# First layer's shared expert for six of eight blocks, taken out of the passes and put beside routing and scatter

## Chip, cores and metric

One core of a Trainium2 chip runs the whole program. The metric is the device time of one execution in microseconds (us), as the median of several runs. A core has five engines that run side by side and meet at semaphores: TensorE (PE in the rows, its weight loads PEld), VectorE (DVE), ScalarE (ACT), GpSimd (POOL) and SyncE (SP), which issues most DMAs.

## What is computed

Two transformer layers on x of 8 x 512 tokens with 256 channels, float32. The change touches the feed-forward half of the first layer only. Cut to what matters:

```python
x = x + _L0_attn_ref(_layernorm(x), ...)          # time mixing, k, v, r, a scan over time, norm, Wo
x = x + _L0_ffn_ref(_layernorm(x), Wg, W1, W2, Ws1, Ws2)

def _L0_ffn_ref(x, Wg, W1, W2, Ws1, Ws2):
    xf = x.reshape(-1, D)
    scores = softmax(xf @ Wg.T)                   # 16 experts
    wk, idx = top_k(scores, 2)
    cw = sum(one_hot(idx, E) * wk[..., None], axis=1)
    h = _gated_mlp_act(einsum('td,edh->teh', xf, W1))
    z = einsum('te,teh,ehd->td', cw, h, W2)       # routed experts
    ys = _gated_mlp_act(xf @ Ws1) @ Ws2           # shared expert: 256 -> 2*256, u * silu(g), 256 -> 256
    return z + ys
```

## The kernel before

The 4096 tokens are cut into NBLK = 8 blocks of 64 time steps of all 8 sequences, 512 tokens a block. The first phase runs over the blocks in ten software-pipelined passes (`stages`): pass j does part a1 of block j (norm, time mixing, projections k, v, r, the scan), part a2 of block j-1 (norm of the mixing output, output projection, sum into X) and part b of block j-2 (second norm, router logits, shared expert). Pass 0 does a1 alone and pass 1 lacks part b; passes 2 to 6 are one hardware loop, pass 7 has no next block to prepare, pass 8 has a2 and b, pass 9 only b. The order of work on each engine is written out by hand in a function `first_layer` per engine; engines execute it in order and wait on semaphores, whose counts the `Tally` objects keep (`at(i, k)`: k events of pass i have happened).

On TensorE a full pass is: `turn` of the normed rows of block j (8 transposes, L1047), the mean matmuls (L1079), `turn` of block j-2's rows, the variance matmuls (L1088), the logits (L1100), `shared_hidden(.., 0)` (L1066, the first 128 of u and of g, 8 records of 512 columns), `mix_project` 0 (L1055), `shared_hidden(.., 1)`, `mix_project` 1, the attention output (L1118), `mix_project` 2 and the shared down projection (L1129). ScalarE copies turned rows out of PSUM (`columns`, L1603), does the silu (`shared_silu`, L1608), and keeps the normed rows of every block in HN0 (L1646), from where they are later scattered. VectorE multiplies silu with u (`shared_gated`, L2186), makes k*v when projection 1 has come (L2230), runs the scan (L2234), the next block's norm, adds sums into X (`added`, L2190 and L2192), and its products at L2257 and L2258 release the next pass's first turn.

After the passes comes the routing: on VectorE the top-8 search, the masks, and, after ScalarE's exponentials (L1651, L1652) and TensorE's two rank matmul pairs (L1138), the scan over counts (L2293) and the positions. When they are there, POOL scatters the 4096 kept rows of HN0, each to two places, to expert tiles in DRAM with 64 indirect DMAs (L944). SP reads the tiles back only when all 64 have landed (L644), and then the loop over 80 expert tiles begins with the turn of the first (L1151). All later stages (gather, the second layer's recurrence, its attention and its experts) don't take part in the change, except that the second layer's first counts of two semaphores are moved.

The program's order is fixed by hand, there is no planner. The lines that matter most:

```python
def shared_hidden(j, n):
    for g in range(2):
        for h in range(KC):
            last = nc.tensor.matmul(PS[:, 6 + g, :], lhsT=ws1[:, h, g * C + n * P:...], rhs=XFB[:, h, :], ...)
    last.then_inc(ug_ready.sem, 1)
```

Of the kernel before, what the change touches and what calls it, by code (L numbers as in the profile page):

```python
# [102 lines left out]
def two_layers(nc, a, out, scratch):  # L103
    ctx = ExitStack()
    with ctx:
# [132 lines left out]
        xnb = part(NT, C)  # L238
        Hh = part(SH, COLS)
        statsb, mvb, sdb, rsb = part(NT, 6), part(NT, 2), part(NT), part(NT)  # L240
        cut[0] = free
# [41 lines left out]
        def again(t, per, before):  # L283

            return Tally(t.sem, per, t.unit, t.start + before * t.unit)
# [249 lines left out]
        h2_kept = again(hn_kept, 1, NBLK)  # L535
        h2_turned = again(turnedb, 1, NBLK)
        ht2_ready = again(xTb_ready, 2, 2 * NBLK)
        lg_ready = again(logits_ready, 1, NBLK)
# [487 lines left out]
        def _(pe):  # L1026
# [35 lines left out]

            def shared_hidden(j, n):
                for g in range(2):
                    for h in range(KC):
                        last = nc.tensor.matmul(PS[:, 6 + g, :], lhsT=ws1[:, h, g * C + n * P:g * C + n * P + P],  # L1066
                                                rhs=XFB[:, h, :], start=h == 0, stop=h == KC - 1)
                last.then_inc(ug_ready.sem, 1)

            def first_layer(j, a1, a2, b, nxt):  # L1070
                j1, j2 = j - 1, j - 2
                if a1:
                    pe.wait_ge(o_ready.sem, o_ready.at(j, 0))
                    turn(j, norm0_ready, xn, 0, turned0)
# [7 lines left out]
                if b:  # L1082
                    pe.wait_ge(z_added.sem, z_added.at(j2, 0))
                    turn(j2, normb_ready, xnb, 6, turnedb)
# [6 lines left out]
                if b:  # L1091
                    if not a1:
                        pe.wait_ge(attn0_added.sem, attn0_added.at(j1, 0))
                    if not a2:
                        pe.wait_ge(attn0_added.sem, attn0_added.at(NBLK, 0))
                    pe.wait_ge(w_loaded, 16 * N_W)
                    pe.wait_ge(xTb_ready.sem, xTb_ready.at(j2, 2))
                    for i in range(NT):
                        for h in range(KC):
                            last = nc.tensor.matmul(PS[:, 4, i * E0:i * E0 + E0], lhsT=XFB[:, h, i * P:i * P + P],  # L1100
                                                    rhs=wgT[:, h, :], start=h == 0, stop=h == KC - 1)
                    last.then_inc(logits_ready.sem, 1)
                    shared_hidden(j2, 0)
                if a1:
                    mix_project(j, 0, 2)
                if b:
                    pe.wait_ge(h_ready.sem, h_ready.at(j2, 1))
                    shared_hidden(j2, 1)
                if a1:
# [12 lines left out]
                if a1:  # L1122
                    pe.wait_ge(k_kept.sem, k_kept.at(j, 2))
                    mix_project(j, 2, 2)
                if b:
                    pe.wait_ge(h_ready.sem, h_ready.at(j2, SH))
                    for i in range(NT):
                        for r in range(SH):
                            last = nc.tensor.matmul(PS[:, 6 + i // 2, (i % 2) * C:(i % 2) * C + C],  # L1129
                                                    lhsT=Hh[:, r, i * P:i * P + P], rhs=ws2[:, r, :],  # L1130
                                                    start=r == 0, stop=r == SH - 1)
                    last.then_inc(z_ready.sem, 1)
            stages(pe, first_layer)

# [5 lines left out]
            last.then_inc(ranks_ready, 1)  # L1140
            pe.wait_ge(pos_ready, 1)

            def expert0_of(q, u):
# [442 lines left out]
        def _(act):  # L1586
# [18 lines left out]

            def shared_silu(j, n):
                act.wait_ge(ug_ready.sem, ug_ready.at(j, n + 1))
                act.activation(Hh[:, n, :], PS[:, 7, :], ACT.Silu).then_inc(silu_ready.sem, 1)  # L1608

            def first_layer(j, a1, a2, b, nxt):  # L1610
                j1, j2 = j - 1, j - 2
                if b:
                    deviations(j2, statsb_ready, mvb, sdb, stdb_ready)
# [11 lines left out]
                if b:  # L1625
                    act.wait_ge(logits_ready.sem, logits_ready.at(j2, 1))
                    apart(act)
                    act.activation(LG0[:, bass.ds(j2 * NT, NT), :], PS[:, 4, 0:NT * E0]
                                   .rearrange("p (i e) -> p i e", i=NT), ACT.Copy).then_inc(logits_kept.sem, 1)
                    shared_silu(j2, 0)  # L1630
                if a1:
# [11 lines left out]
                if b:  # L1643
                    shared_silu(j2, 1)
                    apart(act)
                    act.activation(HN0[:, bass.ds(j2 * NT, NT), :], xnb, ACT.Copy).then_inc(hn_kept.sem, 1)  # L1646
# [4 lines left out]
            act.activation(EX0, EX0, ACT.Exp)  # L1651
            act.activation(WW0[:, 1, :], WW0[:, 1, :], ACT.Exp).then_inc(route_exp, 1)  # L1652

            def rows0_kept(q, u):
# [322 lines left out]
        def _(dve):  # L1977
# [205 lines left out]

            def shared_gated(j, n):
                dve.wait_ge(silu_ready.sem, silu_ready.at(j, n + 1))
                dve.tensor_tensor(Hh[:, n, :], Hh[:, n, :], PS[:, 6, :], ALU.mult).then_inc(h_ready.sem, 1)  # L2186

# [7 lines left out]
            def first_layer(j, a1, a2, b, nxt):  # L2195
                j1, j2 = j - 1, j - 2
                if b:
                    ln_rows(j2, stdb_ready, sdb, rsb, mvb, xnb, normb_ready)
# [25 lines left out]
                if b:  # L2224
                    shared_gated(j2, 0)
                if a1:
# [12 lines left out]
                if nxt:  # L2239
                    ln_stats(j + 1, stats, mv, stats0_ready)  # L2240
                if b:
                    shared_gated(j2, 1)
                if a1:
# [15 lines left out]
                if b:  # L2259
                    dve.wait_ge(z_ready.sem, z_ready.at(j2, 1))  # L2260
                    added(j2, 6, z_added)
                    dve.wait_ge(z_added.sem, z_added.at(j2, 1))
                steps.reset()
# [25 lines left out]
            steps.link(dve.tensor_tensor(WW0[:, 1, :], WW0[:, 1, :], WW0[:, 0, :], ALU.mult))  # L2289

            dve.wait_ge(ranks_ready, 1)
            for e in range(E0):
# [26 lines left out]
            steps.link(dve.tensor_copy(PI0[:, :, 0:NTOK], PF0))  # L2319
            dve.sem_inc(pos_ready, 1)  # L2320
            steps.reset()

# [364 lines left out]
```

## Time and profile before

| | us |
|---|---|
| median of 3 runs (lowest, highest) | 3230.01 (3229.96, 3230.68) |
| the profiled execution, its own time | 3217.81 |
| its span, first to last instruction | 3216.1 |
| busy in the span: TensorE, VectorE, ScalarE, POOL | 2382.7, 1498.8, 1270.0, 331.8 |
| mean granted TensorE clock (1.00 is 2.4 GHz, 0.50 is 1.2 GHz) | 0.889 |

The stage of the change is the first 540 us of the span: passes from 51.4 to 419.3, routing to 445.9, scatter to 528.3, then the expert tiles. A row of a timeline gives the start of a group of like instructions, how long it lasts, engine, line, operation, tile written and tiles read, count, and in brackets how long the engine stood idle before it and what ended that. TensorE records each float32 matmul of these stages as two.

### The profile page before, as it was taken

To read this page: it belongs to the slowest core of one execution; us is meant where nothing else is said; L and a number is where in the kernel's file an instruction comes from. 1 tells how busy PE (TensorE), PEld (TensorE's weight loads), DVE (VectorE), ACT (ScalarE), POOL (GpSimd) and SP (SyncE) were. 2 spreads that over 40 slices of the span, in tenths; PEclk is the share of its full clock that TensorE was granted. 3 is DMA by queue.
4 is the path that set the end of the run, shared out by engine and by line. 5 is a ranking of instruction groups with operands and counts; after the bars stand their busy time and mean duration, and the time that the engine had idled before them with its cause. 6 is when DMAs were issued, how large, how long until landed. Compare 5 with 4: busy or idle time off the path is not lost. (4 is left out here: it accounts for less than half of the span.)

```text
span 3216.1 us, 55934 instructions
## 1 busy us (share of the span) xinstructions
PE 2382.7 (74%) x19162; PEld 1274.4 (40%) x19163; DVE 1498.8 (47%) x3138; ACT 1270.0 (39%) x2404; POOL 331.8 (10%) x348
## 2 busy tenths in 40 slices
PE   2788822664768887879554768787887599999996
PEld 1444501443334444445332522222222555666653
DVE  2766630222377877778732236565654321111124
ACT  0233201221336766667562335464655412333320
POOL 0000034002211001110000210000000070000025
PEclk9889966998879988889786879999999599999998
DMA  8200012222564445644435552122220033111114
GB/s 226 75 0 0 0 46 90 86 85 72 170 139 118 91 91 124 140 96 100 99 69 174 155 138 57 53 63 53 63 56 12 10 119 122 46 44 44 46 57 135
DMA packets 301719, 270.39 MB, mean 84 GB/s; under 512 B 143696, under 2 KB 273888, under 8 KB 299488
## 3 DMA queue, kind: packets, MB, share of 16 engines
q1 hardware_dynamic: 288864, 233.25, 27.3%
q0 software_dynamic: 12672, 34.62, 3.8%
q8 instruction: 125, 2.05, 0.3%
q14 instruction: 58, 0.48, 0.0%
HBM read 145.44 MB, written 122.19 MB: 83 GB/s over the span
## 5 line engine op out<-in xcount | busy, mean ns | idle before, releaser
L2477 DVE TENSOR_REDUCE R<-PS 128x1 f32<-128x512 f32 x512 | 322.5, 684 | 167.6 <-PE PS L1383 161.2
L1877 ACT ACTIVATE R<-PS 128x512 f32<-128x512 f32 x512 | 276.4, 592 | 206.4 <-PE PS L1397 204.8
L1535 PE MATMUL PS<-EXP,R 128*128 x576 | 272.6, 596 | 0.0
L1383 PE MATMUL PS<-EXP 96*128 96x512 bf16 x512 | 192.6, 419 | 85.5 <-DVE R L2477 57.4
L2625 DVE TENSOR_TENSOR R<-R,PS 128x512 f32<-128x512 f32 x72 | 49.5, 687 | 369.2 <-PE PS L1535 369.2
L1700 ACT ACTIVATE EXP<-PS 32x512 f32<-32x512 f32 x256 | 150.5, 588 | 133.5 <-PE PS L1231 131.2
L1691 ACT ACTIVATE EXP<-PS 32x512 f32<-32x512 f32 x256 | 150.3, 587 | 95.0 <-PE PS L1210 92.7
L1397 PE MATMUL PS<-EXP 97*128 97x512 bf16 x512 | 159.8, 399 | 24.2 <-DMA EXP<-R 22.6
L1055 PE MATMUL PS<-EXP,WA 128*128 128x512 f32 x320 | 143.8, 598 | 3.9 <-DVE EXP L2208 3.9
L1383 PEld LDWEIGHTS PS<-EXP 96*128 96x128 bf16 x512 | 46.1, 99 | 253.9 <-DVE R L2477 188.2
L1406 PE MATMUL PS<-R,EXP 128*32 128x512 f32 x1024 | 143.2, 632 | 2.8 <-ACT R L1877 2.7
L1554 PE MATMUL PS<-EXP,R 128*128 x576 | 136.2, 379 | 0.8 <-ACT R L1949 0.8
L1554 PEld LDWEIGHTS PS<-EXP,R 128*128 128x128 f32 x576 | 109.4, 190 | 46.2 <-issue 35.0
L1535 PEld LDWEIGHTS PS<-EXP,R 128*128 128x128 f32 x576 | 98.9, 191 | 70.6 <-issue 70.4
L1174 PE MATMUL PS<-EXP,R 128*128 x320 | 91.9, 410 | 45.5 <-issue 44.4
L2326 DVE TENSOR_TENSOR R<-R,PS 128x128 f32<-128x128 f32 x80 | 23.0, 288 | 213.9 <-ACT R L1670 213.9
L1503 PE MATMUL PS<-R,WA 128*128 x256 | 114.3, 603 | 10.2 <-DVEq L2590 7.6
L1246 PE MATMUL PS<-R,EXP 32*32 32x512 f32 x1024 | 117.8, 600 | 5.3 <-ACT R L1726 5.3
L1231 PE MATMUL PS<-EXP 128*24 128x64 f32 x4096 | 79.1, 235 | 48.1 <-DMA EXP<-kp 22.4
L1202 PE MATMUL PS<-EXP 128*16 128x512 f32 x512 | 76.0, 656 | 51.4 <-DMA EXP<-u 48.7
L1020 POOL DMA_INDIRECT R<-ys,WA x64 | 62.6, 978 | 490.9 <-DMA ys<-R 457.3
L1231 PEld LDWEIGHTS PS<-EXP 128*24 128x24 f32 x4096 | 67.2, 112 | 108.4 <-issue 50.1
(333 smaller groups left out, 4184.0 us busy)
## 6 DMA issues: line engine op xcount, KB each, us to landing
EXP<-stack SPq DMA_DIRECT2D x384, 64.0 KB, 2.2
R<-xs SPq DMA_DIRECT2D x152, 128.0 KB, 2.0
ys<-R SPq DMA_DIRECT2D x152, 128.0 KB, 1.7
stack<-EXP SPq DMA_DIRECT2D x64, 192.0 KB, 2.7
xs<-WA SPq DMA_DIRECT2D x5, 2048.0 KB, 16.1
xs<-WA SPq DMA_DIRECT2D x4, 2304.0 KB, 17.3
qkv<-EXP SPq DMA_DIRECT2D x32, 256.0 KB, 4.2
R<-qkv SPq DMA_DIRECT2D x16, 512.0 KB, 8.6
```

Source lines behind the costliest of these rows:

```text
L1055: last = nc.tensor.matmul(PS[:, bank + d, :], lhsT=w[:, h, d * P:d * P + P], rhs=x[:, h, :], start=h == 0, stop=h == KC - 1)
L1231: last = nc.tensor.matmul(PS[32 * x:32 * x + DH + CH, 6, 64 * m:64 * m + 64], lhsT=ZK[:, g, b2, 4 * x + q, c4, :], rhs=DBD[:, 4 * m + x, : ...
L1246: last = nc.tensor.matmul(PS[rows, bank, :], lhsT=CD[rows, m, h, tap, :], rhs=PRE[rows, m, h, :, tap:tap + TB], start=tap == 0, stop=tap = ...
L1383: nc.tensor.matmul(PS[:, s % 2, :], lhsT=q[0:SROWS, 0, hh, qt * P:qt * P + P], rhs=q[0:SROWS, 1, hh, :], start=True, stop=True).then_inc(m ...
L1397: nc.tensor.matmul(PS[:, 3 + hh, :], lhsT=q[0:SROWS + 1, 1, hh, kt * P:kt * P + P], rhs=q[0:SROWS + 1, 0, hh, :], start=True, stop=True).t ...
L1406: last = nc.tensor.matmul(PS[32 * hh:32 * hh + 32, 7, :], lhsT=VA[n // 4][:, kt, 4 * (n % 4) + hh, :], rhs=PT[kt % 2][:, hh, :], start=kt ...
L1535: last = nc.tensor.matmul(PS[:, bank, :], lhsT=XST[u][:, h, :], rhs=w[:, bass.ds(e, 1), h, :].rearrange("p e n -> p (e n)"), start=h == 0, ...
L1554: last = nc.tensor.matmul(PS[:, 7, 0:C], lhsT=HTT[1 - u][:, r, :], rhs=ed_w[:, bass.ds(e, 1), r, :].rearrange("p e n -> p (e n)"), start=r ...
L1691: last = act.activation(DBD[rows, :, 16 * a:16 * a + 16], PS[rows, 5, :].rearrange("p (m v) -> p m v", v=DH), ACT.Copy)
L1700: last = act.activation(SBD[rows, :, 16 * x:16 * x + 16], PS[rows, 6, :].rearrange("p (m v) -> p m v", v=DH), ACT.Copy)
L1877: act.activation(PT[kt % 2][:, hh, :], PS[:, 3 + hh, :], ACT.Exp, scale=DH ** -0.5)\
L2477: dve.tensor_reduce(MXS[n % 2][:, s:s + 1], PS[:, s % 2, :], AX.X, ALU.max)\
```

## The change

In the first phase the shared expert is left out of passes 2 to 7. Passes 8 and 9 still do it, for their own blocks 6 and 7 (`sh`). The other six blocks (`LATER = NBLK - 2`) follow after the phase: TensorE turns a block's rows again, from HN0 (`turn_kept`), ScalarE copies them to XFB, and the same matmuls, silus, gatings and sums follow in other PSUM banks (hidden 6, 7 and 4, 5; output 0, 1; turned rows 2, 3). Block 0's turn and hidden groups stand ahead of the rank matmuls, its gatings ahead of VectorE's wait for the ranks, its copies behind ScalarE's exponentials; the rest of block 0 and blocks 1 to 5 stand between the positions and the expert tiles. Semaphore counts follow the new order (k2 counts the two early blocks as 0 and 1).

```diff
+        LATER = NBLK - 2
...
-        h2_turned = again(turnedb, 1, NBLK)
-        ht2_ready = again(xTb_ready, 2, 2 * NBLK)
+        h2_turned = again(turnedb, 1, NBLK + LATER)
+        ht2_ready = again(xTb_ready, 2, 2 * (NBLK + LATER))
...
+            def shared_out(j, bank):
+                pe.wait_ge(h_ready.sem, h_ready.at(j, SH))
+                for i in range(NT):
+                    for r in range(SH):
+                        last = nc.tensor.matmul(PS[:, bank + i // 2, (i % 2) * C:(i % 2) * C + C],
+                                                lhsT=Hh[:, r, i * P:i * P + P], rhs=ws2[:, r, :],
+                                                start=r == 0, stop=r == SH - 1)
+                last.then_inc(z_ready.sem, 1)
+
             def first_layer(j, a1, a2, b, nxt):
                 j1, j2 = j - 1, j - 2
+                sh = b and not a1
+                k2 = j2 - LATER
...
                 if b:
-                    pe.wait_ge(z_added.sem, z_added.at(j2, 0))
+                    if sh:
+                        pe.wait_ge(z_added.sem, z_added.at(k2, 0))
                     turn(j2, normb_ready, xnb, 6, turnedb)
...
-                    shared_hidden(j2, 0)
+                if sh:
+                    pe.wait_ge(xTb_ready.sem, xTb_ready.at(j2, 2))
+                    shared_hidden(k2, 0)
                 if a1:
                     mix_project(j, 0, 2)
-                if b:
-                    pe.wait_ge(h_ready.sem, h_ready.at(j2, 1))
-                    shared_hidden(j2, 1)
+                if sh:
+                    pe.wait_ge(h_ready.sem, h_ready.at(k2, 1))
+                    shared_hidden(k2, 1)
...
+                if sh:
+                    shared_out(k2, 6)
+            stages(pe, first_layer)
+
+            def turn_kept(j):
+
+                for h in range(KC):
                     for i in range(NT):
+                        last = nc.tensor.transpose(PS[:, 2 + h, i * P:i * P + P], HN0[:, NT * j + i, h * P:h * P + P],
+                                                   ident[:, :])
+                last.then_inc(turnedb.sem, 1)
+
+            def shared_later(j):
+
+                pe.wait_ge(xTb_ready.sem, xTb_ready.at(NBLK + j, 2))
+                shared_hidden(NBLK - LATER + j, 0)
+                shared_hidden(NBLK - LATER + j, 1, 4)
+            pe.wait_ge(hn_kept.sem, hn_kept.at(NBLK, 0))
+            pe.wait_ge(z_added.sem, z_added.at(NBLK - LATER, 0))
+            turn_kept(0)
+            shared_later(0)
 
             pe.wait_ge(d_iota, 2)
             pe.wait_ge(masks_ready, 1)
...
             pe.wait_ge(pos_ready, 1)
+            for j in range(LATER):
+                if j:
+                    shared_later(j)
+                    pe.wait_ge(z_added.sem, z_added.at(NBLK - LATER + j, 0))
+                if j + 1 < LATER:
+                    turn_kept(j + 1)
+                shared_out(NBLK - LATER + j, 0)
+            pe.wait_ge(z_added.sem, z_added.at(NBLK, 0))
...
             act.activation(WW0[:, 1, :], WW0[:, 1, :], ACT.Exp).then_inc(route_exp, 1)
+            for j in range(LATER):
+                columns(NBLK + j, turnedb, 2, lambda h: XFB[:, h, :].rearrange("p (b t) -> p b t", b=B), xTb_ready)
+                shared_silu(NBLK - LATER + j, 0)
+                shared_silu(NBLK - LATER + j, 1, 5)
...
+            for n in range(SH):
+                shared_gated(NBLK - LATER, n, 6 - 2 * n)
             dve.wait_ge(ranks_ready, 1)
...
             dve.sem_inc(pos_ready, 1)
+            steps.reset()
+            for j in range(LATER):
+                if j:
+                    for n in range(SH):
+                        shared_gated(NBLK - LATER + j, n, 6 - 2 * n)
+                dve.wait_ge(z_ready.sem, z_ready.at(NBLK - LATER + j, 1))
+                added(j, 0, z_added)
+            dve.wait_ge(z_added.sem, z_added.at(NBLK, 0))
             steps.reset()
```

On ScalarE and VectorE the silus, gatings and sums of `first_layer` are put under `sh` in the same way.

## Rows read from the trace of the kernel before

**Rows 1.** Windows: from:to, length, busy PE, PEld, DVE, ACT, POOL, clock, DMA, GB/s

```profile
77.60:109.40 31.80, 21.81 (x56) 11.45 (x56) 25.42 (x60) 7.35 (x12) 0.00 (x0) 0.82 0.64 224
109.40:155.20 45.80, 37.86 (x112) 21.84 (x112) 28.39 (x67) 14.29 (x21) 0.00 (x0) 0.86 0.00 0
445.90:528.30 82.40, 0.00 (x0) 0.00 (x0) 0.00 (x0) 0.00 (x0) 61.65 (x64) 0.50 0.29 102
...
560.00:640.00 80.00, 55.83 (x234) 35.52 (x234) 18.54 (x53) 18.77 (x78) 0.00 (x0) 1.00 0.28 85
```

**Rows 2.** Waits from 80 to 420 us: who waited, for whom, total, times, longest

```profile
DVE EXP L2230 <- PE PS L1055: 54.3, 7, 9.1
```

**Rows 3.** Timeline of TensorE in passes 1, 2 and 5

```profile
77.68 1.97 PE L1047 MATMUL PS<-ident,EXP 128*128 128x128 f32 x8 [8.25 <-DVE EXP L2258]
79.44 2.62 PE L1079 MATMUL PS<-EXP,mean_mat 128*128 128x512 f32 x4
...
109.54 1.96 PE L1047 MATMUL PS<-ident,EXP 128*128 128x128 f32 x8 [8.01 <-DVE EXP L2258]
111.30 3.62 PE L1079 MATMUL PS<-EXP,mean_mat 128*128 128x512 f32 x4
...
118.13 3.49 PE L1088 MATMUL PS<-EXP,mean_mat 128*128 128x512 f32 x4 [2.21 <-ACT EXP L1622]
...
123.34 3.68 PE L1066 MATMUL PS<-R,WA 128*128 128x512 f32 x8
126.86 3.60 PE L1055 MATMUL PS<-EXP,WA 128*128 128x512 f32 x8
...
244.05 1.88 PE L1079 MATMUL PS<-EXP,mean_mat 128*128 128x512 f32 x4
```

**Rows 4.** Timeline of VectorE in passes 1, 2, 6 and 7

```profile
94.76 1.28 DVE L2230 TENSOR_TENSOR EXP<-EXP,PS 128x512 f32<-128x512 f32 x2 [1.22 <-PE PS L1055]
...
108.72 0.68 DVE L2258 TENSOR_TENSOR EXP<-EXP,PS 128x512 f32<-128x512 f32 x1
...
137.36 1.28 DVE L2230 TENSOR_TENSOR EXP<-EXP,PS 128x512 f32<-128x512 f32 x2 [8.98 <-PE PS L1055]
...
327.90 0.68 DVE L2258 TENSOR_TENSOR EXP<-EXP,PS 128x512 f32<-128x512 f32 x1
...
352.88 1.28 DVE L2230 TENSOR_TENSOR EXP<-EXP,PS 128x512 f32<-128x512 f32 x2 [9.06 <-PE PS L1055]
...
358.23 0.69 DVE L2186 TENSOR_TENSOR R<-R,PS 128x512 f32<-128x512 f32 x1
...
364.15 0.68 DVE L2258 TENSOR_TENSOR EXP<-EXP,PS 128x512 f32<-128x512 f32 x1
```

**Rows 5.** Timelines of ScalarE, TensorE and VectorE, pass 9 and routing

```profile
397.57 1.08 ACT L1603 ACTIVATE R<-PS 128x512 f32<-128x512 f32 x2 [5.19 <-PE PS L1047]
...
427.88 0.21 ACT L1652 ACTIVATE WW<-WW 128x32 f32<-128x32 f32 x1
...
402.21 5.15 PE L1066 MATMUL PS<-R,WA 128*128 128x512 f32 x8
...
413.87 3.72 PE L1129 MATMUL PS<-WA,R 128*128 128x256 f32 x16 [1.41 <-DVE R L2186]
429.72 3.75 PE L1138 MATMUL PS<-EXP 128*128 128x512 f32 x4 [12.12 <-DVE EXP L2284]
...
433.58 2.01 DVE L2293 TENSOR_TENSOR_SCAN EXP<-EXP,PS 128x32 f32<-128x32 f32 x16 [2.81 <-PE PS L1138]
```

**Rows 6.** Timelines of POOL (scatter's first and last issue; a later gather) and TensorE

```profile
445.97 1.14 POOL L944 DMA_INDIRECT xs<-R,PI  x1 [25.72 <-DVEq L2320]
...
525.85 0.96 POOL L944 DMA_INDIRECT xs<-R,PI  x1 [0.30 <-issue]
...
926.73 1.38 POOL L964 DMA_INDIRECT WA<-ys,PIX  x1 [0.30 <-issue]
...
530.52 0.66 PE L1151 MATMUL PS<-ident,R 128*128 128x128 f32 x2 [97.05 <-DMA R<-xs]
```

More of the change, by code:

```diff
@@ L1061, in mix_project, with shared_hidden @@
                 project(bank, wT[:, m, :, :], XM[:, m, :, :]).then_inc(proj_ready.sem, 1)
-            def shared_hidden(j, n):
+            def shared_hidden(j, n, bank=6):
                 for g in range(2):
                     for h in range(KC):
-                        last = nc.tensor.matmul(PS[:, 6 + g, :], lhsT=ws1[:, h, g * C + n * P:g * C + n * P + P],
+                        last = nc.tensor.matmul(PS[:, bank + g, :], lhsT=ws1[:, h, g * C + n * P:g * C + n * P + P],
                                                 rhs=XFB[:, h, :], start=h == 0, stop=h == KC - 1)
                 last.then_inc(ug_ready.sem, 1)
+            def shared_out(j, bank):
[6 more added lines that the diff above has]
+                last.then_inc(z_ready.sem, 1)
             def first_layer(j, a1, a2, b, nxt):
                 j1, j2 = j - 1, j - 2
+                sh = b and not a1
+                k2 = j2 - LATER
                 if a1:
@@ L1124, in first_layer @@
                     mix_project(j, 2, 2)
-                if b:
-                    pe.wait_ge(h_ready.sem, h_ready.at(j2, SH))
-                    for i in range(NT):
[L1128 to L1133, printed above, removed]
+                if sh:
[3 more added lines that the diff above has]
+                for h in range(KC):
+                    for i in range(NT):
+                        last = nc.tensor.transpose(PS[:, 2 + h, i * P:i * P + P], HN0[:, NT * j + i, h * P:h * P + P],
[9 more added lines that the diff above has]
+            shared_later(0)
             pe.wait_ge(d_iota, 2)
@@ L1604, in columns, with shared_silu @@
                         .then_inc(done.sem, 1)
-            def shared_silu(j, n):
+            def shared_silu(j, n, bank=7):
                 act.wait_ge(ug_ready.sem, ug_ready.at(j, n + 1))
-                act.activation(Hh[:, n, :], PS[:, 7, :], ACT.Silu).then_inc(silu_ready.sem, 1)
+                act.activation(Hh[:, n, :], PS[:, bank, :], ACT.Silu).then_inc(silu_ready.sem, 1)
             def first_layer(j, a1, a2, b, nxt):
                 j1, j2 = j - 1, j - 2
+                sh = b and not a1
+                k2 = j2 - LATER
                 if b:
@@ L1629, in first_layer @@
                                    .rearrange("p (i e) -> p i e", i=NT), ACT.Copy).then_inc(logits_kept.sem, 1)
-                    shared_silu(j2, 0)
+                if sh:
+                    shared_silu(k2, 0)
                 if a1:
@@ L1643, in first_layer @@
                 if b:
-                    shared_silu(j2, 1)
+                    if sh:
+                        shared_silu(k2, 1)
                     apart(act)
@@ L2182, in input_normal, with shared_gated @@
                 steps.link(dve.tensor_tensor(MSQ[:, j, :], MSQ[:, j, :], rs[:, :], ALU.mult))
-            def shared_gated(j, n):
+            def shared_gated(j, n, bank=6):
                 dve.wait_ge(silu_ready.sem, silu_ready.at(j, n + 1))
-                dve.tensor_tensor(Hh[:, n, :], Hh[:, n, :], PS[:, 6, :], ALU.mult).then_inc(h_ready.sem, 1)
+                dve.tensor_tensor(Hh[:, n, :], Hh[:, n, :], PS[:, bank, :], ALU.mult).then_inc(h_ready.sem, 1)
             def added(j, bank, done):
@@ L2196, in first_layer @@
                 j1, j2 = j - 1, j - 2
+                sh = b and not a1
+                k2 = j2 - LATER
                 if b:
@@ L2223, in first_layer @@
                                                  in1=T2[:, 1, :], op0=ALU.mult, op1=ALU.mult).then_inc(y_scaled.sem, 1)
-                if b:
-                    shared_gated(j2, 0)
+                if sh:
+                    shared_gated(k2, 0)
                 if a1:
@@ L2240, in first_layer @@
                     ln_stats(j + 1, stats, mv, stats0_ready)
-                if b:
-                    shared_gated(j2, 1)
+                if sh:
+                    shared_gated(k2, 1)
                 if a1:
@@ L2258, in first_layer @@
                     dve.tensor_tensor(KV2[:, 1, :], KV[:, 1, :], PS[:, 3, :], ALU.mult).then_inc(o_ready.sem, 1)
-                if b:
-                    dve.wait_ge(z_ready.sem, z_ready.at(j2, 1))
+                if sh:
+                    dve.wait_ge(z_ready.sem, z_ready.at(k2, 1))
                     added(j2, 6, z_added)
-                    dve.wait_ge(z_added.sem, z_added.at(j2, 1))
+                    dve.wait_ge(z_added.sem, z_added.at(k2, 1))
                 steps.reset()
```

## The prediction

> **What bounds the kernel now.** I began with the windows of busy time, one stretch for each pass of the first phase [rows 1]. Pass 1 (77.6 to 109.4 us) has no shared expert and takes 31.8 us; pass 2, the first with all parts, takes 45.8 us, and TensorE is busy for 37.9 us of it, VectorE for 28.4. The reader should see in the third row that TensorE does nothing at all in the 82.4 us of the scatter, and in the fourth that a stage which keeps it 70% busy is granted a clock of 1.00. The table of waits comes next [rows 2]: VectorE's k*v product at line 2230 stood 54.3 us in 7 waits for the projections of line 1055, 9.1 us in the longest. So a full pass is set by TensorE's order of work up to that product, and by VectorE's chain from there to the end of the pass. TensorE's timeline [rows 3] shows why: after the logits come a shared-expert group (123.34 us), a projection (126.86), a second shared-expert group and the second projection, and VectorE starts its product at 137.36 [rows 4]. The two shared-expert groups in between delay the whole pass. What comes after the first layer's passes is serial: ranks, positions, 64 scatter issues on POOL, the first expert tile [rows 5, 6]. Time taken out of the passes therefore moves everything after them, if the work that is put in elsewhere stays covered.
>
> **Passes 2 to 6, the removed groups.** A pass is counted from the end of line 2258, which releases TensorE's next turn: 108.72 + 0.68 = 109.40 for pass 2, 327.90 + 0.68 = 328.58 for the end of pass 6 [rows 4]. That is 219.2 us for five passes, 43.8 each. Up to 123.34 us, 13.94 after its start, pass 2 is as it will be: nothing before that point is removed. From there the first projection takes the place of the shared group: 3.52 us to the next start (123.34 to 126.86) and 3.60 us for the second projection [rows 3], so the product starts 13.94 + 3.52 + 3.60 = 21.1 us into the pass instead of 27.96. The rest has a model in pass 1, which has no shared expert: from the product at 94.76 to the end of line 2258 at 109.40 is 14.64 us [rows 4], with the same scan, norms, attention sum and gate. The new pass is 21.1 + 14.64 = 35.7 us, and five of them save 5 x (43.84 - 35.74) = **40.5 us**. The down projection (3.72 us in the row of pass 9 [rows 5]), the silu, the two gatings and the sum go out of it too; they lie beside this path or behind its end, and so are not counted again.
>
> The new pass ends with TensorE idle for some 8 us, as passes 0 and 1 end now: 8.25 and 8.01 us, after which the turn takes 1.97 and 1.96 us, and the four mean matmuls 2.62 and 3.62 where they take 1.88 at full clock [rows 3]. I therefore keep the timing of pass 2, which starts after such a gap, in all five; the five passes of now start mostly after shorter gaps, so some of the removed work comes back as low clock. This is the largest uncertain term: a pass that starts like pass 1 is 1.0 us shorter.
>
> **Pass 7** has no next block. From the product at 352.88 to 364.15 + 0.68 = 364.83 it takes 11.95 us, of which the gating at 358.23 adds 0.6 [rows 4]. New: 21.1 + 11.35 = 32.45 against 364.83 - 328.58 = 36.25 us, **-3.8 us**.
>
> **Passes 8 and 9** keep a shared expert, for blocks 6 and 7, in the same order with the same banks. I take 0. The gap before pass 8 grows, so its mean matmuls may fall to the low clock: 3.62 - 1.88 = 1.7 us either way bounds it. The index k2 in the tallies adds no wait.
>
> **The routing** gets longer. TensorE now turns block 0 from the kept rows, waits for ScalarE's two copies of the result, and runs both shared groups of block 0 ahead of the rank matmuls. On ScalarE the copies are queued behind the exponentials, which end at 427.88 + 0.21 = 428.09; two copies take 1.08 [rows 5], so the groups start at 429.2, in this trace's times, about when the ranks start now (429.72). Coming from an idle stretch they take 5.15 us for the first (the group of pass 9, which began at low clock [rows 5]) and 3.60 for the second; then the rank matmuls at full clock, half of 3.75: 429.2 + 8.75 + 1.9 = 439.9, where VectorE's scan of the ranks starts at 433.58 now [rows 5]. VectorE has the two gatings ahead of that scan, ready 1.4 us after the second group (the wait in the row at 413.87 us holds a silu and a gating), so the ranks come last. **+6.4 us**, with 4.9 if all is at full clock (3.6 + 3.6 + 1.9) and 13.9 if all is at the low one (twice 7.24 + 3.75). All that is queued behind the scan, positions and scatter, moves by this.
>
> **Under the scatter.** From the positions on, VectorE, ScalarE and TensorE run the rest of the shared expert. POOL's first issue is at 445.97, its last at 525.85, TensorE's first turn of an expert tile at 530.52 [rows 6]: a cover of 84.6 us. TensorE first does a turn and a down projection, at low clock about 2.0 + 7.2 us; then five times two groups, the wait of 1.41 us (in which the next turn of about 1 us lies) and a down projection: 3.6 + 3.6 + 1.41 + 3.72 = 12.3 us. In all 9.2 + 61.7 + a sum of 1.4 = 72 us. It fits with some 12 us to spare, so I take 0. Without this cover it would cost all 72. No instruction is added to POOL, SP or any DMA queue; SP's reads of the rows wait for the scatter as before, and ScalarE's silu table load stands in TensorE's shadow. After such a pause the first tile finds TensorE cold, as now.
>
> The trace of before shows no scatter issue beside work on VectorE. The nearest row from below is the scatter itself, one issue each 1.27 us on average from the first to the last issue; from above a gather issued while VectorE ran through operands in SBUF took 1.38 us instead of 0.96 [rows 6]. I take no loss, since VectorE will be busy for only about 2.7 of each 12.3 us; the upper bound is that every one of its 22 operations there (10 gatings, 12 sums) holds POOL for its whole 0.69 us: 15.2 us. On this the Trainium skill ("SBUF — State Buffer", Who interferes with whom) has a rule against the change: GpSimd and VectorE share a port pair as an exclusive lock. By its conditions an operation with one input in PSUM and no two-port mode holds nothing, which would leave the sum as it is; where the lock is taken, the issuer waits for the whole operation, which is the third rival's mechanism. The gather row agrees that such a delay exists.
>
> **Sum.** -40.5 - 3.8 + 0 + 6.4 + 0 = **-37.9 us**. The profiled execution took 3217.81 us around its span of 3216.1, 0.4% under the median of 3230.01; nothing in the sum scales with that, so I subtract it from the median: **3192 us**. A measurement of this kernel can tell about 0.2%, 6.5 us, from no change.
>
> **Rivals.**
> 1. *The passes stay warm.* If the gap doesn't lower the clock, turn, mean and variance matmuls lose 0.98 + 1.74 + 1.61 us per pass [rows 3], in six passes 26 us: -64, 3166 us. Against it: both gaps of 8 us in the trace were followed by low clock. For it: pass 1 recovered sooner. Chance 0.12, taken as the case in which several passes do.
> 2. *The low clock lasts through both projections*, because TensorE is less busy. Each becomes 3.6 us longer: pass 42.9, saving 4.5 us in five; pass 7 becomes 39.65, 3.4 longer; routing +6.4: +5.3, 3235 us, no change that can be told. Against it: the group at 123.34 ran at full pace after pass 2's gap. Chance 0.03.
> 3. *VectorE holds POOL up during the scatter*: -37.9 + 15.2 = -22.7, 3207 us. Chance 0.10.
> 4. *The cover breaks: slower than before.* The place is TensorE's loop under the scatter. If the clock stays at the level of an idle engine (0.50 in that stretch now [rows 1]), a group is 7.24, the loop 9.2 + 5 x (7.24 + 7.24 + 1.41 + 7.24) + 1.4 = 126 us, 41.7 past the cover; with the cold routing -44.3 + 13.9 + 41.7 = +11.3, 3241 us. It begins to cost when a block takes over 14.8 us, and turns the sign with this routing near 20.9. Against it: stages with TensorE 70% busy run at 1.00 [rows 1], and this loop is busier. Chance 0.03.
>
> That the change doesn't do what it says can't well be: the loop over blocks drops the shared expert by its condition in the code.
>
> **The numbers.** Forecast 0.72. Rivals 1, 2, 3, 4: 0.12, 0.03, 0.10, 0.03. Range 3178 to 3208 us: the upper end takes in rival 3 and the cold routing (+7.5, 3200); the lower end takes in passes that start like pass 1 (-6) and a part of rival 1 (passes of which two are warm throughout, -9, to about 3178 with both). Left out are the rest of rival 1 and rivals 2 and 4, under 0.18. Faster by over 0.2%: 0.72 + 0.12 + 0.10 = 0.94; within 0.2%: 0.03; slower: 0.03.
>
> **What would show it.** Right: passes 2 to 6 of about 35.7 us with a TensorE gap near 8 us each; k*v 21 us into a pass; VectorE's rank scan some 12 us after the end of ScalarE's exponentials instead of 5.5; 64 scatter issues still 1.27 us apart; the last shared sum over 10 us ahead of the first expert tile. Wrong: projections at the low clock, issues spread apart, or an expert loop whose first turn waits for the sum of the shared expert instead of for the rows.

## The result and the profile after

The changed kernel takes 3153.1 us (median of 4 runs, 3145.07 to 3161.69), the kernel before 3230.35 in the same series (4 runs, 3229.96 to 3236.95). The ratio is 0.9765, with a 95% interval of 0.9734 to 0.9797: 77 us faster, where 38 were forecast, and outside the range. The profiled execution took 3145.07 us around a span of 3143.3, that of before 3217.81 around 3216.1, so the two traces differ by only 72.8 us. They are parted best at the first expert tile. In front of it the change was made; behind it not one line of the computation differs.

| | before | after | difference |
|---|---|---|---|
| span to the first expert tile [rows 6] | 530.52 | 484.08 | -46.4 |
| from there to the end | 2685.6 | 2659.2 | -26.4 |

**In front of the first tile.** TensorE's timeline of the changed kernel, passes 2 and 3, then the routing, the scatter and the first tile. Line 1048 turns a block, 1091 and 1101 are the mean and variance matmuls, 1056 the projections, 1067 and 1075 the shared expert's groups and down projections, 1165 the rank matmuls, 1186 the first turn of an expert tile:

```profile
111.20 1.97 PE L1048 MATMUL PS<-ident,EXP 128*128 128x128 f32 x8 [8.02 <-DVE EXP L2303]
112.96 2.40 PE L1091 MATMUL PS<-EXP,mean_mat 128*128 128x512 f32 x4
...
118.44 1.98 PE L1101 MATMUL PS<-EXP,mean_mat 128*128 128x512 f32 x4 [2.21 <-ACT EXP L1659]
...
121.96 7.11 PE L1056 MATMUL PS<-EXP,WA 128*128 128x512 f32 x16
...
144.10 1.97 PE L1048 MATMUL PS<-ident,EXP 128*128 128x128 f32 x8 [8.13 <-DVE EXP L2303]
145.86 3.01 PE L1091 MATMUL PS<-EXP,mean_mat 128*128 128x512 f32 x4
...
376.74 8.85 PE L1067 MATMUL PS<-R,WA 128*128 128x512 f32 x16 [8.88 <-ACT R L1638]
385.43 1.88 PE L1165 MATMUL PS<-EXP 128*128 128x512 f32 x4
...
462.59 3.69 PE L1075 MATMUL PS<-WA,R 128*128 128x256 f32 x16 [1.50 <-DVE R L2229]
484.08 0.66 PE L1186 MATMUL PS<-ident,R 128*128 128x128 f32 x2 [17.80 <-DMA R<-xs]
```

VectorE's timeline of the changed kernel: the ends of passes 1 and 2 (line 2303) with the k*v product of pass 2 between them (2275), the scan of the ranks (2340), and the last two sums of the shared expert (2233, 2235):

```profile
110.38 0.68 DVE L2303 TENSOR_TENSOR EXP<-EXP,PS 128x512 f32<-128x512 f32 x1
...
129.11 1.29 DVE L2275 TENSOR_TENSOR EXP<-EXP,PS 128x512 f32<-128x512 f32 x2 [2.28 <-PE PS L1056]
...
143.28 0.68 DVE L2303 TENSOR_TENSOR EXP<-EXP,PS 128x512 f32<-128x512 f32 x1
...
387.35 1.89 DVE L2340 TENSOR_TENSOR_SCAN EXP<-EXP,PS 128x32 f32<-128x32 f32 x16 [0.40 <-PE PS L1165]
...
466.43 0.69 DVE L2233 TENSOR_TENSOR X<-X,PS 128x512 f32<-128x512 f32 x1 [3.99 <-PE PS L1075]
467.04 0.68 DVE L2235 TENSOR_TENSOR X<-X,PS 128x512 f32<-128x512 f32 x1
```

POOL's timeline of the changed kernel, first and last issue of the scatter:

```profile
399.62 1.14 POOL L945 DMA_INDIRECT xs<-R,PI  x1 [31.74 <-DVEq L2367]
...
479.44 0.96 POOL L945 DMA_INDIRECT xs<-R,PI  x1 [0.30 <-issue]
```

Windows of the changed kernel (columns as in [rows 1]): passes 2 and 3, and the scatter:

```profile
111.10:144.00 32.90, 22.55 (x80) 13.59 (x80) 26.84 (x64) 7.96 (x15) 0.00 (x0) 0.91 0.00 1
144.00:177.50 33.50, 23.17 (x80) 13.79 (x80) 26.98 (x64) 7.96 (x15) 0.00 (x0) 0.86 0.00 0
399.60:482.00 82.40, 63.04 (x216) 39.16 (x215) 14.59 (x22) 11.40 (x20) 61.60 (x64) 0.89 0.29 102
```

Pass 2 runs from 111.06 to 143.96 us, 32.9 us where it took 45.8 [rows 1]. The product starts 18.05 us into it, where VectorE waits 2.28 us for the projections and not 8.98 [rows 4]. The scatter still takes 79.8 us for its 64 issues, 1.27 us apart, and TensorE, idle there before, is now busy for 63.04 of 82.4 us. The last shared sum ends at 467.72, some 16 us ahead of the first tile, which waits for the rows and not for a sum.

**Behind the first tile.** The trace of before wasn't read there for the prediction. The stretch between the same two matmuls, which takes in most of the second layer's attention, takes 431.0 us before and 419.8 after. In VectorE's attention loop (the loop over pairs before line 2512 of the kernel before; 329 instructions, with two steps back to its head) the difference has a place. VectorE's timeline of before around the first step back (line 2508 ends a turn of the loop, 2477 begins the next with its maxima):

```profile
2053.63 0.69 DVE L2508 TENSOR_TENSOR X<-X,PS 128x512 f32 x1 [1.04 <-PE PS L1462]
...
2056.85 0.69 DVE L2477 TENSOR_REDUCE R<-PS 128x1 f32<-128x512 f32 x1 [2.53 <-issue]
...
2059.10 2.69 DVE L2477 TENSOR_REDUCE R<-PS 128x1 f32<-128x512 f32 x4 [1.56 <-PE PS L1383]
```

TensorE's timeline of before at the same place, the score matmuls that wait for the maxima, and a pair of them a little later:

```profile
2057.60 0.61 PE L1383 MATMUL PS<-EXP 96*128 96x512 bf16 x1 [2.55 <-DVE R L2477]
...
2059.85 1.20 PE L1383 MATMUL PS<-EXP 96*128 96x512 bf16 x2 [1.65 <-DVE R L2477]
...
2061.70 1.06 PE L1383 MATMUL PS<-EXP 96*128 96x512 bf16 x2
...
2068.03 0.60 PE L1383 MATMUL PS<-EXP 96*128 96x512 bf16 x2
```

Windows of before, the 17 us from the first step back:

```profile
2053.00:2070.00 17.00, 11.57 (x36) 3.05 (x35) 9.46 (x15) 5.43 (x10) 0.00 (x0) 0.70 0.00 1
```

The same place of the changed kernel on VectorE (lines 2563 and 2532 there), on TensorE, and in the windows:

```profile
1993.18 0.69 DVE L2563 TENSOR_TENSOR X<-X,PS 128x512 f32 x1 [1.04 <-PE PS L1497]
1993.88 6.74 DVE L2532 TENSOR_REDUCE R<-PS 128x1 f32<-128x512 f32 x11
```

```profile
1995.23 0.39 PE L1418 MATMUL PS<-EXP 96*128 96x512 bf16 x1 [0.21 <-DVE R L2532]
```

```profile
1992.60:2009.60 17.00, 13.86 (x67) 3.93 (x66) 12.62 (x21) 10.16 (x21) 0.00 (x0) 1.00 0.08 23
```

Before, VectorE does nothing for 2.53 us at the head of the loop, with "issue" as the end of the wait: no other engine is late. TensorE waits 2.55 us for the first maximum and then for the second, and falls to the lower of its two levels, 1.2 GHz instead of 2.4: a pair of matmuls takes 1.06 to 1.20 us instead of 0.60, and the clock of the 17 us is 0.70 where it is 1.00 after. Between the last instruction of the loop and the next turn's first, the step back itself takes 2.75 and 2.72 us before, 0.23 and 0.22 after. The two steps are 5.0 of the 11 us; the rest goes with the low clock behind them.

What is VectorE waiting for? The DMA queues answer it. In the 5 us around the first step back (2053 to 2058 us before, 1992 to 1997 after), before moves two packets, both of the queue that loads the engines' instructions (q14), and after moves none. Before:

```profile
DMA packets 2, 0.02 MB, mean 3 GB/s; under 512 B 0, under 2 KB 0, under 8 KB 0
q14 instruction: 2, 0.02, 0.9%
```

After:

```profile
DMA packets 0, 0.00 MB, mean 0 GB/s; under 512 B 0, under 2 KB 0, under 8 KB 0
```

The first packet starts 0.98 us after the branch that steps back. By that time it is the loop's own code, loaded again; the experiments bear this out. What differs between the kernels? The change lengthens VectorE's program ahead of this loop. Counted in the built programs, the branch into the loop is instruction 1532 before and 1550 after.

### The profile page after: what moved, and what is told of

It is laid out like the page before. It is cut to its first block and busy times, and to the rows that moved or that the text cites. A ratio compares the mean times of both kernels' runs of the same rounds, so it can differ in the third digit from the quotient of the medians.

```text
span 3143.3 us, 56001 instructions
## 1 busy us (share of the span) xinstructions
PE 2378.1 (76%) x19210; PEld 1282.5 (41%) x19211; DVE 1498.8 (48%) x3138; ACT 1245.6 (40%) x2393; POOL 331.0 (11%) x348
## 5 line engine op out<-in xcount | busy, mean ns | idle before, releaser
L1418 PE MATMUL PS<-EXP 96*128 96x512 bf16 x512 | 185.0, 401 | 80.1 <-DVE R L2532 51.0
L1048 PE MATMUL PS<-ident,EXP 128*128 128x128 f32 x128 | 30.5, 417 | 152.5 <-DVE EXP L2056 95.6
L1997 ACT ACTIVATE R<-PS 128x256 f32<-128x256 f32 x72 | 27.6, 384 | 203.7 <-PE PS L1589 203.7
```

The lines of the kernel that those rows point to most:

```text
L1418: nc.tensor.matmul(PS[:, s % 2, :], lhsT=q[0:SROWS, 0, hh, qt * P:qt * P + P], rhs=q[0:SROWS, 1, hh, :], start=True, stop=True).then_inc(m ...
```

## The experiments

The kernels of one series share the runs of the kernel before. Its median is 3219.67 us (18 runs) beside the first four kernels; 3223.81 (11) beside the pads of 18 and 180, block 0 behind the positions and the added groups; and 3222.15 (15) beside the pads of 3 and 5 and the two with the filled gap.

**The two kernels again.** No edit.

> The kernel before, unchanged, for a second trace and for the spread. Theory 'chance': the stages behind the first expert tile, which the change doesn't touch, took 2685.6 us in the trace of before and 2659.2 in that of after; if that difference of 26 is what low-clock stretches of TensorE happen to do in one execution, this trace has some value between 2655 and 2690 for them, and a first expert tile at 530.5 us again. Theory 'systematic': the changed kernel really runs these stages faster, so this trace gives 2680 to 2700 again.

> The changed kernel, unchanged, for a second trace. Both theories: first expert tile at 484 us, give or take 4. 'Chance': stages behind it between 2655 and 2690 us, and a median nearer to 46 us under that of before than to 77. 'Systematic': 2655 to 2672 us for these stages, median again 70 to 80 us under before.

The kernel before: 3221.98 us, ratio 1.0012 [0.9995, 1.003]. The changed one: 3151.9 us (5 runs), 0.9786 [0.976, 0.9812], -68. The traces have the first tile at 531.4 and 485.4 us, and 2678.8 and 2666.2 us behind it. Both values behind the tile lie inside the range of 'chance', and 2678.8 a little under that of 'systematic', so these traces alone don't part the theories; the medians do, as -68 is nearer to -77 than to -46. So some of the first measurement's -77 was the kernel before on the high side of its spread (3230 of 4 runs against 3220 of 18), but -68 is still far more than the part in front of the first tile gives.

**The saved time given back ahead of the scatter's reads.** VectorE is given idle work, and SP's first read waits for it, so that everything behind starts as late as before:

```diff
 # SP
+            sp.wait_ge(const_ready, 2)
 # VectorE
+            dve.wait_ge(scattered, 16 * 2 * NTOK)
+            hold = SEL0[:, 0, :, :].rearrange("p g e -> p (g e)")
+            steps.link(dve.tensor_scalar(hold, hold, 0.0, 1.0, ALU.mult, ALU.add))
+            for _ in range(13):
+                steps.link(dve.reciprocal(hold, hold))
+            dve.sem_inc(const_ready, 1)
```

> The changed kernel with 13 reciprocals of 512 columns on VectorE (3.35 us each and a multiply, 44 to 46 us in all) between the last landed scatter and the first read of the scattered rows, so that the expert tiles begin at the moment at which they begin before. If the later gain is bound to that moment, the stages behind take what they take in before, and the median is that of before (3230, give or take 5). If it belongs to the changed program whenever it runs, the median is 3153 + 45 = 3198. If it is chance, the stages behind lie between 2655 and 2690 and the median between 3190 and 3225.

First tile at 531.4 us, 2662.3 behind it; 3200.19 us (7 runs), ratio 0.9935 [0.9911, 0.9959]. The first part is as late as in the kernel before, and 19.5 us are still gained. So the gain behind the first tile doesn't come from starting earlier; it belongs to the program. By the medians the moved work is 3200.2 - 3151.9 = 48 us of the 68.

**The moved shared expert left out.** Blocks 0 to 5 get no shared expert at all; VectorE sets the semaphores that it would have counted up:

```diff
-            turn_kept(0)
-            shared_later(0)
...
-            for n in range(SH):
-                shared_gated(NBLK - LATER, n, 6 - 2 * n)
...
+            for t in (turnedb, xTb_ready, ug_ready, silu_ready, h_ready, z_ready, z_added):
+                dve.sem_inc(t.sem, t.per * LATER)
```

> The changed kernel without the moved work: the shared expert of blocks 0 to 5 is left out altogether, its semaphore counts are added by hand. Theory: the part under the scatter is covered, and only block 0's groups ahead of the ranks are on the path, so the first expert tile comes 6 us earlier than in the changed kernel (478) and the median falls by 6. Rival, the moved work slows the scatter or the stages around it: more than 12 us. The scatter's 64 issues stay 1.27 us apart in both if VectorE doesn't hold POOL up.

First tile at 480.3 us, 5.1 earlier than in the second trace of the changed kernel (485.4). The routing itself, from VectorE's first search for maxima to its scan of the ranks, takes 13.9 us instead of 20.4, so 6.5 is what the lengthened routing costs; the passes took 1.3 us more in this execution. The work under the scatter costs nothing. But the time is 3158.25 us (5 runs), 0.9791 [0.9765, 0.9817]: no lower, with 2676.4 us behind the first tile. The trace shows why: this kernel, whose VectorE program is shorter (branch at 1526), has the slow step back again, as its timeline of VectorE at the loop's head shows:

```profile
2003.15 3.28 DVE L2513 TENSOR_REDUCE R<-PS 128x1 f32<-128x512 f32 x5 [2.53 <-issue]
```

**The place of VectorE's code moved alone.** The kernel before gets 18 one-column copies on VectorE behind the positions, as many instructions as the change adds; they write where nothing is read:

```diff
+            for k in range(18):
+                dve.tensor_copy(MX0[:, k // 8, k % 8:k % 8 + 1], zeros[:, k:k + 1])
```

> The kernel before with 18 copies of a single column on VectorE beside the scatter, into a tile that nothing reads any more; nothing else. VectorE's attention loop then begins at instruction 1550 of its program, as in the changed kernel, instead of 1532. Theory 'place of the code': the step back to the head of that loop costs 0.23 us instead of 2.75, twice, TensorE no longer waits 2.5 us for the first maximum and keeps its clock, and the stages behind the first expert tile fall to 2659 to 2670 us: median 12 to 22 us under before, with the first expert tile still at 531. Rival, the later gain comes from something else in the changed kernel: the step stays 2.75 us or the median stays within 4 us of before.

3203.4 us (6 runs), ratio 0.9937 [0.9919, 0.9956]: instructions that do nothing make the kernel 20 us faster. The step back takes 0.23 us, the same attention stretch 419.1, and the first tile stands at 533.0. Its timeline of VectorE at the first step:

```profile
2051.91 0.69 DVE L2510 TENSOR_TENSOR X<-X,PS 128x512 f32 x1 [1.04 <-PE PS L1462]
2052.61 6.74 DVE L2479 TENSOR_REDUCE R<-PS 128x1 f32<-128x512 f32 x11
```

The other way round, the changed kernel gets 180 such copies behind its last shared sum (`range(180)` in the same lines), which puts the branch at 1730.

> The changed kernel with 180 such copies on VectorE (some 11 us) behind its last shared sum, in the idle time ahead of the expert tiles; VectorE's attention loop then begins at instruction 1730. Theory 'place of the code', if what counts is how the loop of 329 instructions lies against pieces of 256: it lies in three pieces again (as from 1532 and 1526, not as from 1550 and 1566), the step back costs 2.7 us again, and the median rises by 10 to 20 us over the changed kernel with the first expert tile unmoved at 485. Rival, the copies only shift things: no change beyond 4 us.

The step back takes 2.80 and 2.73 us, the attention stretch 429.0; 3162.41 us (5 runs), 0.9809 [0.9792, 0.9827], against 0.9786 of the changed kernel. So copies as such don't help: 180 of them bring the slow step back. The direction is as expected; the size, 10 us by the medians and 7 by the ratios, is smaller than the 20 that the same place costs in the kernel before, though the intervals are too wide to call them different.

**Smaller pads in the kernel before**, `range(3)` and `range(5)` in the same lines, to find the border.

> The kernel before with 3 single-column copies on VectorE in the place of the 18: the attention loop begins at instruction 1535. Theory 'place of the code', with a border at 1536: the step back still costs 2.7 us and the median stays within 4 us of before. Rival, the copies themselves help (any number of them): 12 us or more under before.

> The same with 5 copies: the attention loop begins at instruction 1537. Theory, border at 1536: the step back costs 0.23 us and the median is 12 to 22 us under before. Rival, another border or none there: as with 3 copies.

Both have the quick step back (0.23 us), with 3199.83 us (6 runs, 0.9933 [0.9909, 0.9958]) and 3208.34 (10 runs, 0.9954 [0.9938, 0.997]). Their traces have the first tile at 542.0 and 541.5 us, so they gain nothing in front of it; the part behind it takes 2665.8 and 2669.1. With 3 the slow one was expected, and that fell: the expectation took the branch into the loop, at 1535, for part of it. The loop's own first instruction is the next one. Counted from it, the slow starts are 1527, 1533 and 1731, the quick ones 1536, 1538, 1551 and 1567.

**Block 0 behind the positions.** Its two shared groups and gatings go from the routing to the loop under the scatter, with the other five blocks:

```diff
 # TensorE
-            shared_later(0)
...
             for j in range(LATER):
-                if j:
-                    shared_later(j)
+                shared_later(j)
 # VectorE
-            for n in range(SH):
-                shared_gated(NBLK - LATER, n, 6 - 2 * n)
```

> The changed kernel with block 0's two shared groups and its gatings moved from ahead of the ranks to behind the positions, with those of the other blocks. Theory: ranks come back to where they were before, the first expert tile comes 6 us earlier (479), and the 9 us more under the scatter fit into the 16 us that are spare there; median 6 us under the changed kernel, as far as its spread lets that be told. Rival, there is no room: the tile moves by less than 2 us.

3140.93 us (5 runs), 0.975 [0.9729, 0.9771], the fastest here with the last kernel below. That is 11 us under the changed kernel's median, where 6 were expected; the two intervals overlap. TensorE's timeline, rank matmuls and first tile:

```profile
378.52 3.38 PE L1164 MATMUL PS<-EXP 128*128 128x512 f32 x4 [9.48 <-DVE EXP L2328]
...
478.69 0.66 PE L1185 MATMUL PS<-ident,R 128*128 128x128 f32 x2 [10.15 <-DMA R<-xs]
```

The ranks come right behind the exponentials, the routing takes 13.9 us again instead of 20.4, and the first tile is 5.4 us earlier than at 484.08, although the scatter now covers a sixth block's groups: the tile still waits for the rows.

**More work under the scatter.** The first shared group of blocks 1 to 5 is computed three times, some 35 us more for TensorE:

```diff
+                for _ in range(2 if j else 0):
+                    shared_hidden(NBLK - LATER + j, 0, tell=False)
```

> The changed kernel with the first shared group of blocks 1 to 5 computed three times over, 35 us more of TensorE under the scatter. Theory, the cover is the scatter and some 16 us of it are spare: the first expert tile comes 17 to 20 us later (502 to 505) and waits for the shared sum, median 17 to 20 us over the changed kernel. Rival, the added work costs its whole 35 us or nothing.

3173.89 us (5 runs), 0.984 [0.9822, 0.9859]. TensorE's timeline, first tile:

```profile
504.25 0.44 PE L1189 MATMUL PS<-ident,R 128*128 128x128 f32 x2 [1.49 <-DVE X L2238]
```

It now waits for VectorE's sum, not for the rows: of some 35 us, 504.2 - 484.1 = 20 came through. So the cover is real and had about 15 us left, as the 16 us of the trace say.

**The gap at the end of a pass filled.** Seven matmuls of 512 columns, whose result nobody reads, follow the last projection of passes 2 to 6; and the same together with block 0 behind the positions:

```diff
+                if a1 and b and nxt:
+                    for _ in range(7):
+                        nc.tensor.matmul(PS[:, 7, :], lhsT=ident[:, :], rhs=XFB[:, 0, :], start=True, stop=True)
```

> The changed kernel with 7 idle matmuls of 512 columns (some 6.3 us) behind the last projection of passes 2 to 6, into a PSUM bank that the next turn overwrites: TensorE's gap of 8 us ahead of each next turn shrinks to some 2. Theory, the gap is what drops the clock at the start of the passes: turn and mean matmuls at 1.1 and 1.9 us instead of 2.0 and 3.2, each of passes 3 to 7 about 2.2 us shorter, the first expert tile 9 to 12 us earlier (474). Rival, VectorE's chain hides the slow start, or the filling delays the turn: less than 3 us.

> Both in one: the gaps filled and block 0 behind the positions. If the two are independent, the first expert tile is at 468 and the median 15 to 18 us under the changed kernel; if the filling gives nothing, it is that of block 0 behind the positions alone (479).

Alone: 3152.97 us (5 runs), 0.9783 [0.976, 0.9806], no gain; the first tile comes at 488.8 us where 474 was expected, and passes 2 to 6 take 175.5 us, more than in any other trace of the changed order. Together: 3142.14 (5 runs), 0.9748 [0.9726, 0.977], the same as block 0 alone, with the tile at 476.8. TensorE's timeline of the first, with the idle matmuls (line 1144), the turn and the mean of pass 3:

```profile
137.36 6.17 PE L1144 MATMUL PS<-R,ident 128*128 128x512 f32 x14
...
145.65 1.62 PE L1048 MATMUL PS<-ident,EXP 128*128 128x128 f32 x8 [2.11 <-DVE EXP L2306]
147.05 3.08 PE L1091 MATMUL PS<-EXP,mean_mat 128*128 128x512 f32 x4
```

Its windows, the filled stretch, the gap that is left, and the stretch behind it:

```profile
137.30:143.60 6.30, 6.23 (x15) 2.47 (x13) 5.85 (x19) 1.24 (x2) 0.00 (x0) 1.00 0.00 1
143.60:145.60 2.00, 0.00 (x0) 0.00 (x0) 1.93 (x9) 0.30 (x1) 0.00 (x0) 1.00 0.00 0
145.60:150.20 4.60, 4.55 (x15) 2.79 (x16) 1.53 (x6) 1.08 (x2) 0.00 (x0) 0.63 0.00 0
```

The gap is down from 8.13 us to 2.11, the filled stretch runs at 1.00, and the clock behind it is still 0.63, with mean matmuls of 3.08 us. So a gap of 8 us isn't needed for the low clock: shortening it to 2.1 us doesn't keep the clock up here. What lowers it is open.

## Why the prediction was wrong

**The step that failed** is the sentence that time taken out of the passes "moves everything after them", and with it a sum that ends at the first expert tile. Behind the tile the change adds and removes nothing, but it moves VectorE's later code to another place in its program, and that place decides what a step back in the attention loop costs. The place alone is worth 20.4, 22.3 and 13.8 us in the padded kernels by their medians, 18.8 on average, and 19.5 in the one that was held back. In the traces it lies in the attention. There are fourteen, with those of before and after. From the first maximum of the attention to the last (line 2477 before, 2532 after) the four with the slow step back take 559.7 to 573.6 us, 566.0 on average, and the ten with the quick one 547.6 to 560.3, 551.7 on average. The stretch from the first tile to the first maximum (1354.3 and 1355.6 on average) and the one behind the last (756.4 and 757.6) show no such difference. In the kernel before alone it is 20 us: 568.6 and 573.6 against 549.4 to 552.1 with the pads.

Of the -26.4 us of the first two traces, 18.8 lie in the attention. Another 10.6 lie ahead of it, in stages that take anything from 1348.5 to 1362.3 us in the fourteen traces, and 1361.3 and 1348.5 in the two of the kernel before: that part is spread. The part in front of the tile, 48 us, would by itself have left the time inside the range, at 3182 us.

The trace of before shows the step back in its answer for the line of the maxima: what VectorE was idle for ahead of it, with the total and the number of times.

```profile
L2477 DVE TENSOR_REDUCE R<-PS x512: 675/681/693, 1891.9 to 2460.5; 128x1 f32<-128x512 f32 x171
its engine sat idle before it (us, times) until:
  PE PS L1383: 161.2, 113
  issue: 5.1, 2
```

Two waits of 2.5 us for nothing that the profile shows, on an engine for which TensorE then waits, are the two steps back.

With the 48 us of the moved work and the 18.8 of the padded kernels the sum is -67, against -68 in the second comparison. One point stays open: in the changed kernel the slow step back costs only some 10 us. The medians say 7 to 13 (the one left out, and the one with 180 copies), and the traces 9 (562.0 and 559.7 us of attention, against 551.9 on average in the seven quick ones, which spread over 13 us). Why it is half as much as in the kernel before isn't shown.

**Passes 2 to 6:** the mechanism was right, the low clock was mis-sized. Forecast 5 x 35.7 = 178.5 us, in this trace 168.7 (32.9, 33.5, 35.4, 33.2, 33.7), in six of the others 171.5 to 172.0. In those six pass 2 took 36.0 to 36.2 us, as forecast, but passes 3, 5 and 6 took 33.2 to 33.7 in all seven: the failing term is the price of pass 2 taken for all five. In pass 2 of this trace the difference lies ahead of the product: 18.05 us into the pass instead of 21.1, with mean matmuls of 2.40 instead of 3.62 and variance matmuls of 1.98 instead of 3.49 [rows 3]; the two projections (7.11 for 7.12) and the rest from the product on (14.85 for 14.64) came as forecast. The gap of 8 us was there as said. This is rival 1 in small: passes in which a part stays warm.

**Pass 7** took 32.1 us (forecast 32.45). **Passes 8 and 9** with what follows up to the routing's first maximum took 55.1 for 54.5 (forecast no change). **The routing:** from that maximum to the scan of the ranks 20.4 us, before 14.3, so +6.1 for +6.4; leaving the moved work out and moving block 0 on each gave 6.5 back. **Under the scatter:** forecast no loss and 12 us to spare, measured none and 16. Rival 4 is out: the clock under the scatter was 0.89 and not 0.50. The added groups show that its bound is real, but some 15 us away. Rival 3 is out: 64 issues in 79.8 us beside VectorE's 22 operations are as many as in 79.9 without. The Trainium skill's condition ("SBUF — State Buffer", Who interferes with whom), that an operation with at most one input in SBUF and outside the two-port modes doesn't contend with GpSimd, agrees with that. **Rival 2** didn't come: both projections ran at full pace (7.11 us in each of passes 2 to 6).

In front of the first tile, then, -46.4 came for -37.9: passes 2 to 6 are 9.8 us shorter than forecast, and 1.3 us went the other way, as pass 1 ended 1.7 us later, at 111.06 us and not at 109.40 [rows 4].

## What to carry to other kernels

Work moved from a chain into a stretch in which its engines idle costs only what comes ahead of the stretch's own first step: put all of it behind that step, as block 0 behind the positions shows (6.5 us of routing). An edit ahead of a long hardware loop also moves the loop's code; look for a wait that ends with "issue" at the loop's head, and for packets of the instruction queue behind the branch, before crediting or blaming the edit for time far behind it, and tell the two apart with instructions that do nothing. Three idle copies on VectorE were worth 0.7% here.

## What the runs showed of the hardware

**A short wait at a loop's head costs more than itself**, since TensorE's clock falls behind it: 2.55 us of waiting, then pairs of matmuls at 1.06 to 1.20 us instead of 0.60. In the stretch that takes 431.0 us before, two steps of 2.5 us made 11 to 12 us (419.8 after, 419.1 with 18 copies).

**A busy stretch and a short gap didn't keep TensorE's clock up:** behind the idle matmuls came 6.23 us of work at 1.00, a gap of 2.11 us, and then 0.63.
